# A layernorm's reciprocal root on GpSimd: log, exponential and refinement, or one power

## What was changed

POOL computes (v + eps) to the power of minus one half with two instructions: an addition of eps, and an elementwise power with a tile that holds -0.5. ACT's logarithm and exponential go at these places, and so do four of POOL's five instructions of the refinement. POOL now waits for DVE's statistics themselves. The first 8 columns of the first layernorm keep the old way. A memset of the exponent tile is added to the setup. In the diff, the semaphores of the seeds, the renamed calls and the counts of the setup are left out.

```diff
+        minus_half = sb("minus_half", [P, NTOK // P])
-        trs = sb("trs", [P, 4, CS])
+        trs = sb("trs", [P, 2, CS])
...
+            nc.gpsimd.memset(minus_half[:, :], -0.5).then_inc(setup, 1)
...
-            def refine(v, rs, seeded, steps, base, done):
-                seeded()
-                nc.gpsimd.tensor_scalar(rs[1], v, LN_EPS, None, ALU.add).then_inc(steps, 1)
-                pool.wait_ge(steps, base + 1)
-                nc.gpsimd.tensor_tensor(rs[1], rs[1], rs[0], ALU.mult).then_inc(steps, 1)
-                pool.wait_ge(steps, base + 2)
-                nc.gpsimd.tensor_tensor(rs[1], rs[1], rs[0], ALU.mult).then_inc(steps, 1)
-                pool.wait_ge(steps, base + 3)
-                nc.gpsimd.tensor_scalar(rs[1], rs[1], -0.5, 1.5, ALU.mult, ALU.add).then_inc(steps, 1)
-                pool.wait_ge(steps, base + 4)
-                nc.gpsimd.tensor_tensor(rs[2], rs[1], rs[0], ALU.mult).then_inc(done, 1)
-            def tail_refine(f):
-                refine(tstat[:, :, 1], [trs[:, i, :] for i in (1, 2, 3)], lambda: pool.wait_ge(tseed, f + 1),
-                       tstep, 4 * f, trs_ready)
+            def root(v, shifted, out, steps, count, done):
+                nc.gpsimd.tensor_scalar(shifted, v, LN_EPS, 1.0, ALU.add, ALU.mult).then_inc(steps, 1)
+                pool.wait_ge(steps, count)
+                nc.gpsimd.tensor_tensor(out, shifted, minus_half[:, 0:shifted.shape[1]], ALU.pow).then_inc(done, 1)
+            def tail_root(f):
+                pool.wait_ge(tstat_ready, CS * (f + 1))
+                root(tstat[:, :, 1], trs[:, 0, :], trs[:, 1, :], tstep, f + 1, trs_ready)
...
                 if window == -1 and gap == 19:
-                    refine(fstat[:, FIRST:, 1], [frs[:, i, FIRST:] for i in (1, 2, 3)], lambda: pool.wait_ge(fseed[1], 1),
-                           fstep[1], 0, fstep[1])
-                    pool.wait_ge(fstep[1], 5)
+                    pool.wait_ge(fstat_ready, CHUNKS)
+                    root(fstat[:, FIRST:, 1], frs[:, 0, FIRST:], frs[:, 3, FIRST:], fstep[1], 1, fstep[1])
+                    pool.wait_ge(fstep[1], 2)
...
-                    nc.gpsimd.tensor_scalar(frs[:, 4, FIRST:], frs[:, 4, FIRST:], -1.0, None, ALU.mult).then_inc(frs_ready[1], 1)
+                    nc.gpsimd.tensor_scalar(frs[:, 4, FIRST:], frs[:, 4, FIRST:], -1.0, 1.0, ALU.mult, ALU.mult).then_inc(frs_ready[1], 1)
                 if tail_ is not None and gap == 19:
-                    tail_refine(tail_)
+                    tail_root(tail_)
...
             def tail(gap, f):
-                if gap == 18:
-                    act.wait_ge(tstat_ready, CS * (f + 1))
-                    nc.scalar.activation(trs[:, 0, :], tstat[:, :, 1], ACT.Ln, bias=eps[:, 0:1]).then_inc(tlog, 1)
-                if gap == 19:
-                    act.wait_ge(tlog, f + 1)
-                    nc.scalar.activation(trs[:, 1, :], trs[:, 0, :], ACT.Exp, scale=-0.5).then_inc(tseed, 1)
...
-                if window == -1 and gap in (18, 19):
-                    front_seeds(1, gap - 18)
```

More of the change, by code:

```diff
@@ L261, in adaln_kernel @@
                              "dbias_filled"))
-        flog, fseed, fstep, frs_ready = ([sem(f"{n}{k}") for k in range(2)] for n in ("flog", "fseed", "fstep", "frs_ready"))
-        tlog, tseed, tstep, trs_ready = (sem(n) for n in ("tlog", "tseed", "tstep", "trs_ready"))
+        flog, fseed, tstep, trs_ready = (sem(n) for n in ("flog", "fseed", "tstep", "trs_ready"))
+        fstep, frs_ready = ([sem(f"{n}{k}") for k in range(2)] for n in ("fstep", "frs_ready"))
         staged = [sem(f"staged{k}") for k in range(2)]
@@ L287, in adaln_kernel @@
         FRONT = 10
-        SETUP = 15
+        SETUP = 16
         TABLE_GAP = 9
@@ L459, in _ @@
             nc.gpsimd.iota(lane_i[:, :], pattern=[[1, 1]], base=0, channel_multiplier=1).then_inc(setup, 1)
-            pool.wait_ge(setup, 11)
+            pool.wait_ge(setup, 12)
             nc.gpsimd.affine_select(out=ident[:, :], in_=ident[:, :], compare_op=ALU.not_equal, fill=1.0, base=0,
@@ L520, in gap_work @@
                 if window == -1 and gap == 19:
-                    refine(fstat[:, FIRST:, 1], [frs[:, i, FIRST:] for i in (1, 2, 3)], lambda: pool.wait_ge(fseed[1], 1),
-                           fstep[1], 0, fstep[1])
-                    pool.wait_ge(fstep[1], 5)
+                    pool.wait_ge(fstat_ready, CHUNKS)
+                    root(fstat[:, FIRST:, 1], frs[:, 0, FIRST:], frs[:, 3, FIRST:], fstep[1], 1, fstep[1])
+                    pool.wait_ge(fstep[1], 2)
                     nc.gpsimd.tensor_tensor(frs[:, 4, FIRST:], fstat[:, FIRST:, 0], frs[:, 3, FIRST:], ALU.mult).then_inc(fstep[1], 1)
-                    pool.wait_ge(fstep[1], 6)
-                    nc.gpsimd.tensor_scalar(frs[:, 4, FIRST:], frs[:, 4, FIRST:], -1.0, None, ALU.mult).then_inc(frs_ready[1], 1)
+                    pool.wait_ge(fstep[1], 3)
+                    nc.gpsimd.tensor_scalar(frs[:, 4, FIRST:], frs[:, 4, FIRST:], -1.0, 1.0, ALU.mult, ALU.mult).then_inc(frs_ready[1], 1)
                 if tail_ is not None and gap == 19:
-                    tail_refine(tail_)
+                    tail_root(tail_)
                 f = routed(window)
@@ L582, in _ @@
                 if t == 5:
-                    tail_refine(SEGS - 1)
+                    tail_root(SEGS - 1)
                 pool.wait_ge(places_read, 2 * (t + 1))
@@ L980, in tail, with front_seeds @@
                                    ).then_inc(read["rows"], 1)
-            def front_seeds(k, step):
-                part = slice(0, FIRST) if k == 0 else slice(FIRST, CHUNKS)
+            def front_seeds(step):
+                part = slice(0, FIRST)
                 if step == 0:
-                    act.wait_ge(fstat_ready, (FIRST, CHUNKS)[k])
-                    nc.scalar.activation(frs[:, 0, part], fstat[:, part, 1], ACT.Ln, bias=eps[:, 0:1]).then_inc(flog[k], 1)
-                else:
-                    act.wait_ge(flog[k], 1)
-                    nc.scalar.activation(frs[:, 1, part], frs[:, 0, part], ACT.Exp, scale=-0.5).then_inc(fseed[k], 1)
+                    act.wait_ge(fstat_ready, FIRST)
+                    nc.scalar.activation(frs[:, 0, part], fstat[:, part, 1], ACT.Ln, bias=eps[:, 0:1]).then_inc(flog, 1)
+                else:
+                    act.wait_ge(flog, 1)
+                    nc.scalar.activation(frs[:, 1, part], frs[:, 0, part], ACT.Exp, scale=-0.5).then_inc(fseed, 1)
             def routing(gap, f):
@@ L1033, in _ @@
             for step in range(2):
-                front_seeds(0, step)
+                front_seeds(step)
             act.wait_ge(loaded["attn"], 16 * ATTN_LOADS)
@@ L1102, in normalise @@
                 for c in range(CS):
-                    V.tensor_scalar(xn[1][:, c * P:(c + 1) * P], FT[:, c * P:(c + 1) * P], tstat[:, c, 0:1], trs[:, 3, c:c + 1],
+                    V.tensor_scalar(xn[1][:, c * P:(c + 1) * P], FT[:, c * P:(c + 1) * P], tstat[:, c, 0:1], trs[:, 1, c:c + 1],
                                     ALU.subtract, ALU.mult).then_inc(read["x1T"], 1)
@@ L1440, in _ @@
             rs = [frs[:, i, 0:FIRST] for i in (1, 2, 3)]
-            dve.wait_ge(fseed[0], 1)
+            dve.wait_ge(fseed, 1)
             V.scalar_tensor_tensor(rs[1], fstat[:, 0:FIRST, 1], LN_EPS, rs[0], ALU.add, ALU.mult).then_inc(fstep[0], 1)
```

## What the kernel has to compute

```python
def _layernorm(x, axis=-1, eps=1e-05):
    m = jnp.mean(x, axis=axis, keepdims=True)
    v = jnp.var(x, axis=axis, keepdims=True)
    return (x - m) / jnp.sqrt(v + eps)
...
h = _layernorm(x) * (1 + ca) + sa
x = x + ga * attn(h)          # two projections, conv, selective scan over 1024 steps, 16 states
h = _layernorm(x) * (1 + cb) + sb
x = x + gb * moe(h)           # softmax router, the best 2 of 8 experts, gate/up/silu/down
```

## The kernel as it stood

| | |
|---|---|
| median of three runs | 699.82 us |
| profiled execution, first to last instruction | 716.2 us (the page gives no time around it) |
| PE busy | 619.3 us, 86% |
| DVE busy | 551.1 us, 77% |
| ACT busy | 542.8 us, 76% |
| POOL busy | 512.8 us, 72% |
| mean granted TensorE clock | 0.978 of full speed |

### One profiled run, no edit

The page is one execution under the profiler, slowest core; times in us unless marked ns, Lnnn a source line. Parts: engine busy times, 40 slices in busy tenths (PEclk is TensorE's granted clock), DMA queues, the critical chain, the costliest instruction groups (busy, mean ns, idle before and its releaser), DMA issues.

```text
span 716.2 us, 14511 instructions
## 1 busy us (share of the span) xinstructions
PE 619.3 (86%) x4435; PEld 514.5 (72%) x4435; DVE 551.1 (77%) x1170; ACT 542.8 (76%) x1023; POOL 512.8 (72%) x479
## 2 busy tenths in 40 slices
PE   3878789989979988998998995878798878899995
PEld 3435757857857767776786784767688878899994
DVE  4357689899999999989999999899954663555553
ACT  3268989989998998998998998889655543565650
POOL 3147969878899899899899999868735445444440
PEclk9999999999999999999999999899999999999997
DMA  7030534445734633553344533596112222222535
GB/s 231 2 118 2 139 89 151 112 127 166 233 103 133 170 103 102 147 156 105 99 121 132 141 101 102 156 238 163 39 47 58 59 56 65 62 67 62 166 123 184
DMA packets 65197, 82.93 MB, mean 116 GB/s; under 512 B 6961, under 2 KB 55153, under 8 KB 61025
## 3 DMA queue, kind: packets, MB, share of 16 engines
q1 hardware_dynamic: 59648, 70.78, 36.3%
q0 software_dynamic: 4320, 9.12, 3.8%
q10 hardware_dynamic: 1152, 2.10, 0.8%
HBM read 52.19 MB, written 29.78 MB: 114 GB/s over the span
## 4 chain that ended last, share of the span: by engine, by line
PE 40%; ACT 37%; DVE 11%; issue 8%; another core or an unknown queue 2%; DMA 2%; ACTq 0%; DVEq 0%; SPq 0%
PE psum L594 25%; PE psum L598 15%; ACT S L1019 13%; ACT dA L1027 12%; DVE ring L1383 4%; ACT L958 1%; ACT xn L923 1%; DMA ring<-results 1%; ACT L1027 1%; ACT soft L951 1%; ACT soft L950 1%; ACT soft L958 1%; ACT soft L955 1%; ACT hT L905 1%
## 5 line engine op out<-in xcount | busy, mean ns | idle before, releaser
L564 POOL TENSOR_TENSOR ring<-ring,Cb 128x1024 f32<-128x1024 f32 x128 | 279.9, 2188 | 37.2 <-DVE ring L1383 36.8
L598 PEld LDWEIGHTS psum<-ident,S 128*128 128x128 f32 x1024 | 118.7, 142 | 112.7 <-issue 66.4
L598 PE MATMUL psum<-ident,S 128*128 128x128 f32 x1024 | 158.8, 279 | 42.5 <-POOL S L547 13.7
L1019 ACT ACTIVATE S<-duT,BT 128x256 f32<-128x256 f32 x384 | 166.5, 502 | 25.3 <-DVE duT L1123 22.6
L1027 ACT ACTIVATE dA<-delta,A 128x512 f32<-128x512 f32 x256 | 178.7, 716 | 8.6 <-DVE ring L1383 8.5
L598 PE MATMUL psum<-ident,ring 128*128 128x128 f32 x1088 | 159.7, 278 | 5.4 <-DMA ring<-results 5.3
L1383 DVE TENSOR_TENSOR_SCAN ring<-dA,state,psum 128x512 f32<-128x512 f32 x128 | 157.7, 1265 | 1.0 <-PE psum L598 0.4
L1383 DVE TENSOR_TENSOR_SCAN ring<-dA,psum 128x512 f32<-128x512 f32 x128 | 150.1, 1206 | 8.8 <-PE psum L598 8.2
L586 POOL DMA_INDIRECT results<-xn,result_at x71 | 69.0, 972 | 92.2 <-DVE xn L1516 76.5
L598 PEld LDWEIGHTS psum<-ident,ring 128*128 128x128 f32 x1088 | 129.0, 144 | 6.7 <-DMA ring<-results 5.9
L594 PE MATMUL psum<-uT,S 128*128 128x128 f32 x852 | 109.7, 279 | 1.6 <-DVE uT L1494 1.2
(11 more groups left out here) (226 smaller groups left out, 739.0 us busy)
## 6 DMA issues: line engine op xcount, KB each, us to landing
Cb<-c_rows SPq DMA_DIRECT2D x32, 1024.0 KB, 6.0
token_rows<-zeros SPq DMA_DIRECT2D x64, 272.0 KB, 6.7
uT<-token_rows SPq DMA_DIRECT2D x71, 68.0 KB
ring<-results SPq DMA_DIRECT2D x8, 512.0 KB
xT<-in_xT SPq DMA_DIRECT2D x4, 512.0 KB, 5.4
out_T<-xT ACTq DMA_DIRECT2D x8, 256.0 KB, 2.3
stage<-in_xT SPq DMA_DIRECT2D x6, 256.0 KB, 7.8
gateup_w<-in_gate SPq DMA_DIRECT2D x1, 1408.0 KB, 10.3
```

Of the source, the lines that this page charges most:

```text
L564: nc.gpsimd.tensor_tensor(ring[:, k % RING, :, 0:BANK], ring[:, k % RING, :, 1:], Cb[:, group_ % 2, own, :].unsqueeze(1).to_broadcast([P, ...
L598: return nc.tensor.matmul(out, block_in, ident[at, at], is_transpose=True, start=start, stop=True, skip_group_check=True)
L1019: nc.scalar.activation(S[:, k % S_SLOTS, c, :], duT[:, s % 2, c, :], ACT.Identity, scale=BT[:, s % 2, c, n:n + 1]).then_inc(scaled_act, 1)
```

## Forecast, written ahead of the run

DVE was taken as the bound, full where ACT loses work. All terms counted nothing except window 8's -0.5 us, limited by POOL's root: 699.82 to 699.3 us, "the same"; range 692 to 712, the forecast's own 698 to 701.

## On the chip

About level: a run takes 0.29% less time than it did.

The changed kernel takes 698.54 us (median of 15 runs, 697.26 to 699.33) where the kernel before, run beside it, takes 700.73 (15 runs, 698.60 to 702.44). The ratio is 0.9971, with a 95% interval of 0.9961 to 0.9982: about 2 us faster, and within the 0.5% that the prediction called no change. It had forecast 0.5 us less, 699.3 from 699.82. The sign came out, and so did "the same"; the size, about 2 us against 0.5, did not, because one term was read from an execution with pauses of its own. The interval leaves out 1, so these runs do tell 2 us from no change, and the 3.5 us that the prediction took for the least that can be told was too wide.

What follows compares the result with a forecast made beforehand.

Steps and rivals of the forecast that it cites:

- ACT in windows 1 to 7: Logarithm, exponential and window 7's two table loads leave ACT: 2.3 us over windows 1 to 6, 3.1 in 7; costed at nothing.
- The rival that ACT is the bound: ACT, not DVE, bounds the kernel: 2.3 + 3.1 + 2.2 = 7.6 us go, 692.2 us; chance 0.18.
- The price of the power: POOL's root: four-column power taken at 0.6 us, bounds 0.2 and 2.87; root 0.43 us shorter, break-even 1.03.
- this sign of being wrong: PE waiting for POOL's share of S at the end of windows 1 to 6 would show the forecast wrong.
- Window -1: POOL's 24-column power, 2.6 us, hidden under 7.0 us of cover; ACT's table load moves to tanh, 1.3 us later: nothing.
- a sign of being wrong: POOL's share of S starting after 55.8 in window -1 would show the forecast wrong.
- The rival of the slow first power: Delay ahead of window -1's root, 9 us or more in all: some 2 us slower, 701.8 us; chance 0.04.
- Window 8, 0.5 us of 2.2: Tile stage: PE loses 2.2 us, mostly to three table loads; POOL's root limits the gain to 0.5 us.
- the step's own formula: Window 8's normalise starts at 539.43 + 0.275 + 0.6 = 540.31: POOL's root start, addition with wait, then power.
- the second rival: Tile stage gains in full: tile 4's output and POOL's root come earlier, 2.2 us saved, 697.6 us; chance 0.09.
- The dear power, slower: Power from about 1.5 us makes POOL's queue late: 710.6 us at 2.87, 719.8 if it grows with columns; chance 0.22.
- the prediction's price: Windows 1 to 6: POOL makes up 0.47 us of a delay at its next wait; the rest shows whole.

Runs made afterwards that it cites:

- the second profile: The kernel before, unchanged, profiled again without the first profile's pauses: 698.8 us in its run, span 696.9.

## Afterwards

### Why the prediction was right, and where it was not

*ACT in windows 1 to 7, costed at nothing: shown by the profiles, left open by the runs.* Two kernels with the old tails there leave windows 0 to 6 at 395.2 us and window 7 within 0.3, while their medians are 1.0 and 0.7 us above those of the kernels with the power there too, not clear of noise. The freed time became idle time on ACT, as the earlier trace rows said: its waits for duT grew from 18.8 to 20.2 us and those for the scan from 8.4 to 10.1 (with the old tails in windows 1 to 7 they are 19.9 and 7.3, so the tails' share went to the waits for the scan). Not as forecast is where: in window 3 the wait for duT is 2.81 us (2.79 before, 0.4 more expected), and the time shows one wait earlier, at DVE's scan.

*The rival that ACT is the bound, 692.2: fell.* Of its 7.6 us, the 5.4 of windows 1 to 7 did not come: the whole gain is about 2.

*The price of the power: mis-sized.* 0.6 us was taken and 1.04 measured, just at the break-even of 1.03. In windows 1 to 6 that changed nothing, since the old root took as long. So the nothing for POOL there came true by luck: that DVE would hide a root 0.43 us shorter was not tested. Against it speaks that in windows 2 to 6 of the kernel before PE already waits for POOL's share of S right behind the root (1.42 us in window 2, before and after, so this sign of being wrong could not tell), and that DVE there stands for PE ahead of a duT, 0.24 us in window 2, 0.33 in window 4 and 0.71 in window 6 of the second profile. The wide power took 4.21 us where 2.6 was estimated: three sizes (1.04 for 4 columns, 1.77 for 8, 4.21 for 24) give about 0.16 us a column on a base of 0.4, where 0.1 on 0.2 was assumed. The bounds, 0.2 and 2.87, held the four columns.

*Window -1: shown.* The 4.21 us were hidden, with 1.89 us of POOL's cover left, and the table load moved to the tanh as predicted (POOL's timeline, then ACT's, in the changed kernel, to be read against the earlier trace rows):

```profile
49.53 4.21 POOL L498 TENSOR_TENSOR frs<-frs,minus_half 128x24 f32<-128x24 f32 x1
...
56.24 2.18 POOL L542 TENSOR_TENSOR S<-duT,BT 128x256 f32<-128x256 f32 x3 [1.89 <-DVE duT L1110]
```

```profile
50.38 1.28 ACT L923 ACT_TABLE_LOAD   x1
51.67 1.31 ACT L923 ACTIVATE u<-psum,zhalf 128x512 f32<-128x512 f32 x2
56.19 1.30 ACT L1006 ACTIVATE S<-duT,BT 128x256 f32<-128x256 f32 x3 [3.19 <-DVE duT L1110]
```

POOL's share of S starts after 55.8, a sign of being wrong, but it does so in the second profile of the kernel before as well (56.09), and duT releases it in both. The first power also started without a delay: this one began 0.09 us behind the addition and lies near the line of the other two. The rival of the slow first power fell. The Trainium skill (GPSIMD Engine Reference, "Instruction dispatch") has some 6 us for the first call of a freshly loaded kernel; no such time shows here for an elementwise power.

*Window 8, 0.5 us of 2.2: POOL does come last, but the term was mis-sized and the path to PE misread.* The step is "So what is late next is POOL, and the normalise starts at 539.43 plus the root's own time". The sentence ahead of it, "The loads do not gate that output", held: counted from ysb, POOL's root starts at 21.01 us in the undisturbed profile of before and at 21.00 in the changed kernel. What failed is the size. Tile 4's output had been held by a 1.52 us pause on DVE that belongs to one execution. In that one the root stood at 22.67 us after ysb and the normalise at 24.06, 1.39 later; in the undisturbed one they stand at 21.01 and 23.51, 2.50 apart, because there the normalise stands behind the loads. With the rows of the undisturbed profile the step's own formula gives 538.68 + 0.275 + 1.04 = 540.0, 1.2 before the 541.18 of before; measured from ysb the normalise came 1.15 us earlier (23.51 to 22.36).

The path was the second error. The prediction let the loads reach PE only by way of the normalise and what stands behind it on DVE. In the undisturbed profile PE loses its time at the products behind the late Silu, and nothing at the transposes of the normalised rows. So 1.15 us on DVE went with 1.74 on PE: the 2.27 lost to the Silu came back, less 0.53 that PE now loses to the normalise. As an estimate from these rows, with p at 0.6 the normalise would have started at 539.7 and PE would not have waited its 0.31: the second rival, 2.2 us nearly in full. With 1.74, what happened is nearer to that rival's size than to the forecast's, though POOL does come last, as the forecast had it; the wait of DVE for POOL did grow, from 0.46 us in the first profile and none in the second to 1.03.

On the table loads the runs side with the rows. In the undisturbed profile of before, two Silus of ACT that are 2.12 us apart after stand 5.62 apart (533.48 and 539.10), 3.5 us more for three loads, a logarithm and an exponential. By an estimate from the Trainium skill (ScalarE: Activation LUTs, "What ACT_TABLE_LOAD costs"), with its drain, the three would take 8.0 us; 1283 ns each and no drain is what shows.

*The dear power, slower: not here, but real.* The two kernels with extra powers cost 5.3 and 21.1 us over the changed kernel's 698.54, where 3.5 and 16 were expected by the prediction's price. That price nearly holds in the windows whose clock does not fall; what it left out is that with a longer wait PE's granted clock can fall, as it did in three windows of five with one power more and in four with three.

### What to carry to other kernels

Before a wait of half a microsecond in one profile is taken as what comes last, look at whether an engine ahead of it paused for "issue" or "remote"; a span 16 us above the runs was the warning here. With a second profile of the same kernel the same formula gives 1.6 us instead of 0.5 at the assumed price of the power, and 1.2 at the measured one; 1.15 came at the normalise and 1.74 in the stage. Work taken off an engine pays only in the stretch where the next engine in line is not full: by the profiles the same edit was worth nothing seven times and 1.74 us once. When whole runs differ by 0.3% and their ends vary as much, cut the profiles at instructions that both kernels share: the tile stage repeats to 0.03 us. A cut shows one execution, so what the medians say and no stage shows stays open.

### What the runs showed of the hardware

- POOL's elementwise power: 1.04 us over 128x4, 1.77 over 128x8, 4.21 over 128x24, against 0.2 for an addition of the same four columns.
- A two-operation tensor_scalar was shorter on POOL than a one-operation one with the same operand: 194 ns against 224 for the addition of eps to four columns.
- DVE's 128x1024 product takes 1.98 us alone and 2.86 beside POOL's addition of the same width.
- After waits of 4.44 and 3.05 us PE's next products ran at nearly half pace (1.06 against 0.60 us, 1.97 against 1.09) at a granted clock of 0.50, and a delay of 3.03 us on POOL cost 2.79 to 3.97 us a window.
